# Seven block products for eight in the first layer of an expert

### Which function is being tuned?

```python
capacity = int(T / E * CAP_FACTOR)                  # T = 2048, E = 8, factor 1.25: 320 slots
probs = softmax(x @ Wr)
topk_probs, topk_experts = top_k(probs, 2)
buf = zeros((E, B, capacity, C)).at[e_flat, b_idx, pos_c].add(x_rep * keep)
h = relu(einsum('ebnc,ech->ebnh', buf, W1) + b1)    # C = 512, H = 2048
y = einsum('ebnh,ehc->ebnc', h, W2) + b2
```

### Which lines change?

With p a column group of the lower half of H and p+8 its partner in the upper half, W1 is cut into four blocks (two halves of the inner dimension by two halves of H) and a unit's tokens into four (two halves of the inner dimension by two batches). Eight block products become seven, on sums of blocks: the four sums of weights and the four of tokens are made in float32 by VectorE and split into high part and remainder like the rest. Four results of a pair of column groups are put together in PSUM (U bank: products 1, 6, 7, 4 on top of one another and read between them; V bank: 5, 3; product 2 alone) and in float32 in SBUF. TensorE's products, ScalarE's reads and VectorE's additions stand in a table of slots with a period of seven slots for a pair. The first unit stays as it was.

The float32 stage is half as large, since the sums of weights take the other half. So the weights of experts 1 to 7 are loaded twice: once for the largest magnitude, once for the cast. The plain token rows have one buffer for all units but the first, loaded when the first layer of the unit before has ended. The remainders of the first expert's W1 move from behind the last attention block into it.

```diff
+NP = HC // 2
+PERIOD = 7
+SLOT_P1, SLOT_P2, SLOT_P6, SLOT_P5, SLOT_P7, SLOT_P4, SLOT_P3 = 0, 3, 4, 6, 8, 12, 16
+SLOT_R0, SLOT_R1, SLOT_H11, SLOT_R2, SLOT_H22, SLOT_Q21, SLOT_H21, SLOT_H12 = 1, 5, 5, 9, 11, 13, 14, 18
+SLOT_C11, SLOT_L11, SLOT_C22, SLOT_L22, SLOT_L21, SLOT_C12, SLOT_L12 = 4, 6, 10, 12, 15, 17, 20
+NSLOT = PERIOD * (NP - 1) + SLOT_L12 + 1
...
+        half_h = H // 2
+        wide = half_h // 2
+        stage_q = reg_d[:, 0:4 * half_h].rearrange("p (q c h) -> p q c h", q=4, c=2)
+        w_11 = [w1s[s][:, 0:2, 0:half_h] for s in range(2)]
+        w_12 = [w1s[s][:, 2:4, 0:half_h] for s in range(2)]
+        w_22 = [w1s[s][:, 2:4, half_h:H] for s in range(2)]
+        w_s3 = [w1s[s][:, 0:2, half_h:H] for s in range(2)]
+        d16 = reg_d[:, 4 * half_h:].bitcast(F16).rearrange("p (w s c h) -> p w s c h", w=2, s=2, c=2)
+        w_s1 = [d16[:, 0, s, :, :] for s in range(2)]
+        w_s2 = [d16[:, 1, s, :, :] for s in range(2)]
+        w_s4 = [reg_e[:, 5120:5120 + half_h].bitcast(F16).rearrange("p (c h) -> p c h", c=2),
...
+            def bring(n, q, src):
+                if n == 0:
+                    sp.wait_ge(s_wlo, 6)
+                wait(sp, s_rel[q], n)
+                sp.dma_start(stage_q[:, q, :, :], src).then_inc(s_fill[q], 16)
+
+            def bring_w1(e, n, f):
+                for q in range(4):
+                    i, j = q // 2, q % 2
+                    h0 = i * half_h + f * wide
+                    bring(n + f, q, w1[e, 2 * j * P:(2 * j + 2) * P, h0:h0 + wide].rearrange("(c p) h -> p c h", p=P))
...
             def next_unit(v):
-                wait(sp, s_mm1, 2 * HC * (v - 1))
+                wait(sp, s_p3, NP * (v - 1))
                 wait_alone(sp, s_meta, v - 1)
-                wait_alone(sp, s_xt, 16 * v)
                 load_unit(v, v % 2)
...
+                bring_w1(0, fill_w1(0), 0)
+                bring_w1(0, fill_w1(0), 1)
+                for e in range(E):
+                    if e > 0:
+                        bring_w2(e, fill_w2(e), 1)
+                        load_b(e)
                     if e + 1 < E:
-                        load_w1(e + 1)
+                        bring_w1(e + 1, fill_max(e + 1, 0), 0)
+                    if e > 0:
+                        next_unit(2 * e + 1)
+                    if e + 1 < E:
+                        bring_w1(e + 1, fill_max(e + 1, 0), 1)
+                        bring_w2(e + 1, fill_max(e + 1, 1), 0)
+                        bring_w2(e + 1, fill_max(e + 1, 1), 1)
+                        bring_w1(e + 1, fill_w1(e + 1), 0)
                         next_unit(2 * e + 2)
-                        next_unit(2 * e + 3)
+                        bring_w1(e + 1, fill_w1(e + 1), 1)
+                        bring_w2(e + 1, fill_w2(e + 1), 0)
...
+                if k == SLOT_R0:
+                    wait(act, s_p1, n + 1)
+                    wait(act, s_l11, n - 1)
+                    a.activation(part_of[:, n % 2, :], u_bank, ACT.Identity, bias=ba[:, p:p + 1],
+                                 scale=HID_SHIFT).then_inc(s_r0, 1)
...
+                if k == SLOT_H11:
+                    wait(act, s_c11, n + 1)
+                    a.activation(hid[:, 0, p, 0:CAP], part_of[:, n % 2, :], ACT.Relu).then_inc(s_h11, 1)
...
+            def x_hi(v):
+
+                wait(act, s_x32, 5 * v)
+                a.activation(x_mix[:, 0:KC, :], x32[:, :, :], ACT.Copy).then_inc(s_thi, 1)
+
+            act.wait_ge(s_t2, TB * NB)
             for e in range(E):
                 for u in range(2):
                     v = 2 * e + u
-                    wait(act, s_b1s, e + 1)
-                    for i in range(2 * HC):
-                        hb, b = i // 2, i % 2
-                        wait(act, s_mm1, 2 * HC * v + i + 1)
-                        wait(act, s_hlo, 2 * HC * v + i + 1)
-                        bias = b1s[:, 2 * u + b, hb:hb + 1]
-                        src = bank_h[i % 4][:, 0:CAP]
-                        a.activation(rt[:, i % 4, :], src, ACT.Relu, bias=bias, scale=HID_SHIFT).then_inc(s_r, 1)
-                        a.activation(hid[:, 0, hb, b * CAP:(b + 1) * CAP], src, ACT.Relu, bias=bias,
-                                     scale=HID_SHIFT).then_inc(s_hhi, 1)
-                        if v == 0:
-                            last_block(i)
-                        if u == 0 and i in W2_HI[e > 0]:
-                            w_hi_quarter(e, 1, W2_HI[e > 0].index(i))
-                if e + 1 < E:
-                    w_hi(e + 1, 0)
+                    if v == 0:
+                        first_unit()
+                    else:
+                        wait(act, s_b1s, e + 1)
+                        wait(act, s_tlo, v)
+                        for t in range(NSLOT):
+                            for p in range(NP):
+                                pair_step(v, p, t - PERIOD * p)
+                            if u == 0 and t % PERIOD == 3 and t // PERIOD < 8:
+                                w2_hi(e, t // PERIOD)
+                    if u == 0 and e == 0:
+                        sums_hi(0, 0)
+                    if u == 1 and e + 1 < E:
+                        blocks_hi(e + 1, 0)
+                        sums_hi(e + 1, 0)
+                    if v + 1 < 2 * E:
+                        x_hi(v + 1)
+                    if u == 0 and e == 0:
+                        sums_hi(0, 1)
+                    if u == 1 and e + 1 < E:
+                        blocks_hi(e + 1, 1)
+                        sums_hi(e + 1, 1)
...
+                if i == 15:
+                    dve.wait_ge(s_xn, 16 * TB * NB)
+                    w_lo(0, 0, 0)
+                    w_lo(0, 0, 1)
                 if has(i, 0):
                     mix(q, j, 2)
+                if i == 15:
+                    w_lo(0, 0, 2)
+                    w_lo(0, 0, 3)
...
+                if k == SLOT_C11:
+                    wait(dve, s_r0, n + 1)
+                    wait(dve, s_p2, n + 1)
+                    v_.scalar_tensor_tensor(part_of[:, n % 2, :], bank_p2[:, 0:CAP], HID_SHIFT, part_of[:, n % 2, :],
+                                            ALU.mult, ALU.add).then_inc(s_c11, 1)
+                if k == SLOT_L11:
+                    wait(dve, s_h11, n + 1)
+                    v_.scalar_tensor_tensor(hid[:, 1, p, 0:CAP], part_of[:, n % 2, :], 0.0, hid[:, 0, p, 0:CAP],
+                                            ALU.max, ALU.subtract).then_inc(s_l11, 1)
...
+            def sums(e, f):
+
+                k0 = 4 * (2 * e + f)
+                q0, q1, q2, q3 = (stage_q[:, q, :, :] for q in range(4))
+                for q in range(4):
+                    wait(dve, s_fill[q], 16 * (fill_w1(e) + f + 1))
+                if e > 0:
+                    wait(dve, s_alo, 3 * (2 * (e - 1) + f) + 3)
+                v_.tensor_tensor(q3, q2, q3, ALU.add).then_inc(s_ssum, 1)
+                wait(dve, s_ssum, k0 + 1)
+                v_.tensor_tensor(q2, q0, q2, ALU.subtract).then_inc(s_ssum, 1)
+                wait(dve, s_ssum, k0 + 2)
+                v_.tensor_tensor(q0, q3, q0, ALU.subtract).then_inc(s_ssum, 1)
+                wait(dve, s_ssum, k0 + 3)
+                v_.tensor_tensor(q1, q1, q0, ALU.subtract).then_inc(s_ssum, 1)
...
+            def x_sums(v):
+
+                k0 = 5 * (v - 1)
+                x11, x12 = x32[:, 0:2, 0:CAP], x32[:, 0:2, CAP:UNIT]
+                x21, x22 = x32[:, 2:4, 0:CAP], x32[:, 2:4, CAP:UNIT]
+                wait(dve, s_xt, 16 * (v + 1))
+                wait(dve, s_p3, NP * (v - 1))
+                wait(dve, s_l12, NP * (v - 1))
+                v_.tensor_tensor(x32[:, :, :], x_raw[:, 0:KC, :], x_raw[:, KC:2 * KC, :], ALU.add).then_inc(s_x32, 1)
+                wait(dve, s_x32, k0 + 1)
+                v_.tensor_tensor(x11, x12, x11, ALU.subtract).then_inc(s_x32, 1)
+                wait(dve, s_x32, k0 + 2)
+                v_.tensor_tensor(x12, x22, x12, ALU.subtract).then_inc(s_x32, 1)
+                wait(dve, s_x32, k0 + 3)
+                v_.tensor_tensor(x22, x22, x11, ALU.subtract).then_inc(s_x32, 1)
+                wait(dve, s_x32, k0 + 4)
+                v_.tensor_tensor(x21, x21, x22, ALU.subtract).then_inc(s_x32, 1)
+
+            def x_lo(v):
+
+                wait(dve, s_thi, v)
+                v_.tensor_tensor(x_mix[:, KC:2 * KC, :], x32[:, :, :], x_mix[:, 0:KC, :], ALU.subtract).then_inc(s_tlo, 1)
...
+                if u == 1 and more:
+                    if t == 0:
+                        blocks_lo(e + 1, 0)
+                        sums(e + 1, 0)
+                    if t == 1:
+                        sums_lo(e + 1, 0)
+                        scale_tail(e + 1, 1)
+                        x_sums(v + 1)
+                    if t == 2:
+                        blocks_lo(e + 1, 1)
+                        sums(e + 1, 1)
+                        x_lo(v + 1)
+                    if t == 3:
+                        sums_lo(e + 1, 1)
+                    if t == 4:
```

(303 more changed lines are left out.)

123 lines of the change are left out of this document (103 added, 20 removed).

### What does the profiler show before the change?

How to read it: one execution, slowest core, us unless ns; L and a number is a source line. 1 busy time by engine, 2 the same in 40 slices (tenths; PEclk the granted TensorE clock), 3 DMA queues, 4 the chain that set the end, 5 groups by cost and what they waited for, 6 DMA issues and landing times.

```text
span 2328.7 us, 34164 instructions
## 1 busy us (share of the span) xinstructions
PE 2259.3 (97%) x13610; PEld 1266.2 (54%) x13610; DVE 1208.1 (52%) x2188; ACT 929.6 (40%) x1930; POOL 378.1 (16%) x334
## 2 busy tenths in 40 slices
PE   4899999999899999999999999999999999999997
PEld 1345455545474656556564656556464655656463
DVE  6399899889773445334343524434352444435231
ACT  4256666657261614233241514233260514234140
POOL 1014433433313020111102010100201010010101
PEclk7999999999999999999999999999999999999999
DMA  6669997665755133122405221340423134131101
GB/s 233 215 163 250 221 264 193 153 182 128 172 149 136 28 100 100 19 69 55 109 10 121 91 29 46 78 105 13 100 78 64 24 100 104 15 85 39 19 5 23
DMA packets 308768, 238.04 MB, mean 102 GB/s; under 512 B 239643, under 2 KB 239643, under 8 KB 304512
## 3 DMA queue, kind: packets, MB, share of 16 engines
q1 hardware_dynamic: 286848, 193.71, 31.8%
q0 software_dynamic: 21760, 42.14, 9.3%
HBM read 100.92 MB, written 93.01 MB: 83 GB/s over the span
## 4 chain that ended last, share of the span: by engine, by line
PE 93%; DVE 2%; ACT 2%; DMA 1%; SPq 1%; issue 1%; POOL 0%; ACTq 0%; DVEq 0%; POOLq 0%
PE bank L1505 35%; PE bank L1487 34%; PE bank L1408 20%; PE bank L1363 1%; PE bank L1330 1%; PE bank L1374 1%; ACT reg_b L795 1%; DMA reg_e<-reg_e 1%; SPq L415 0%; PE bank L1323 0%; ACT reg_c L829 0%; DVE reg_a L1224 0%; DMA reg_d<-in_wmod 0%; SPq L407 0%; DVE mxw L958 0%
## 5 line engine op out<-in xcount | busy, mean ns | idle before, releaser
L1487 PE MATMUL bank<-reg_e,reg_a 128*128 128x320 f16 x6144 | 841.7, 299 | 11.9 <-DVE reg_a L1224 9.9
L1505 PE MATMUL bank<-reg_b,reg_c 128*128 128x512 f16 x3840 | 831.7, 379 | 1.0 <-DVE reg_b L1224 1.0
L1487 PEld LDWEIGHTS bank<-reg_e,reg_a 128*128 128x128 f16 x6144 | 600.9, 98 | 251.4 <-DVE reg_a L1224 10.4
L828 ACT ACTIVATE reg_e<-bank,b1s 128x320 f32<-128x320 f32 x512 | 272.3, 532 | 1063.0 <-issue 744.1
L1505 PEld LDWEIGHTS bank<-reg_b,reg_c 128*128 128x128 f16 x3840 | 375.6, 98 | 452.0 <-issue 1.9
L1408 PE MATMUL bank<-reg_c 128*128 128x512 f16 x2304 | 511.5, 381 | 11.8 <-DMA reg_c<-reg_a 11.8
L1287 DVE TENSOR_TENSOR reg_c<-reg_e,reg_c 128x320 f16<-128x320 f32 x512 | 250.7, 491 | 373.5 <-ACT reg_c L829 371.8
L1408 PEld LDWEIGHTS bank<-reg_c 128*128 128x128 f16 x2304 | 223.7, 98 | 275.2 <-issue 20.4
L1242 DVE SCALAR_TENSOR_TENSOR reg_e<-bank,inv,reg_e 128x512 f32<-128x512 f32 x80 | 60.1, 751 | 597.4 <-PE bank L1505 597.4
L634 POOL DMA_INDIRECT out_dram<-reg_e,midx x80 | 160.7, 2009 | 1087.9 <-DVE reg_e L1246 1041.5
L829 ACT ACTIVATE reg_c<-bank,b1s 128x320 f16<-128x320 f32 x512 | 273.2, 534 | 0.0
(11 more groups left out here) (180 smaller groups left out, 1114.1 us busy)
## 6 DMA issues: line engine op xcount, KB each, us to landing
reg_d<-in_w SPq DMA_DIRECT2D x64, 1024.0 KB, 5.7
slot_rows<-zrow SPq DMA_DIRECT2D x32, 516.0 KB, 5.3
reg_b<-in_x SPq DMA_DIRECT2D x16, 1024.0 KB, 7.2
out_dram<-reg_b SPq DMA_DIRECT2D x16, 1024.0 KB, 6.1
slot_rows<-zrow SPq DMA_DIRECT2D x32, 129.0 KB, 5.0
reg_d<-in_wmod SPq DMA_DIRECT2D x4, 1024.0 KB, 14.5
reg_e<-mod_rows SPq DMA_DIRECT2D x7, 512.0 KB, 4.6
reg_e<-in_wq SPq DMA_DIRECT2D x4, 768.0 KB, 13.1
```

What stands on the lines that cost most here:

```text
L828: a.activation(rt[:, i % 4, :], src, ACT.Relu, bias=bias, scale=HID_SHIFT).then_inc(s_r, 1)
L1487: ins = mm(bank_h[i % 4][:, 0:CAP], w1s[ws][:, kc, hb * P:(hb + 1) * P], xT_of(v)[:, 4 * xs + kc, b * CAP:(b + 1) * CAP], start=kc == 0 an ...
L1505: ins = mm(bank_y[i % 2][:, :], hid[:, hs, hc, t * P:(t + 1) * P], w2s[:, ws, hc, :], start=hc == 0 and hs == 0 and ws == 0, stop=hc == HC ...
```

### How long did it take before?

| | |
|---|---|
| time, median of 3 runs | 2335.54 us (2334.1 to 2338.29) |
| time of the profiled execution | 2330.57 us |
| its span in the profile | 2328.7 us |
| granted TensorE clock, mean | 0.988 of full |
| TensorE matmuls busy | 2259.3 us, 97% of the span |
| VectorE busy | 1208.1 us, 52% |
| ScalarE busy | 929.6 us, 40% |
| GpSimd busy | 378.1 us, 16% |
| first-layer matmuls (line 1487) | 6144, 841.7 us |
| second-layer matmuls (line 1505) | 3840, 831.7 us |
| mean DMA traffic | 102 GB/s |

### Did it help?

New time over old: 0.9747, so faster.

| | before | after |
|---|---|---|
| time, median | 2334.82 us (4 runs, 2333.66 to 2338.29) | 2276.62 us (4 runs, 2273.8 to 2278.5) |
| ratio, 95% interval | | 0.9747 (0.973 to 0.9764) |
| span of the profiled execution | 2328.7 us | 2274.0 us |
| TensorE / VectorE / ScalarE busy | 97 / 52 / 40% | 96 / 72 / 46% |
| granted TensorE clock, mean | 0.988 | 0.982 |

What follows compares the result with a forecast made beforehand. The prediction took TensorE to set the expert stage's time: 2335.5 - 98 (fewer matmuls) + 9 (fill and drain) - 6 (remainders moved) = 2240.5, plus 5 for colliding loads and late outputs; it predicted 2245 us, 2230 to 2278 in 8 of 10 cases.

Steps and rivals of the forecast that it cites:

- 48 matmuls fewer in each of 15 units: First layer on TensorE: 336 matmuls instead of 384 per unit, 6.5 us less each, about 98 us over 15 units.
- filling and draining the pipeline: First layer of each unit: TensorE stalls only where the pipeline fills and drains, about 0.6 us a unit, 9 us.
- the other engines fit beside it: Per 5.7 us column pair: ScalarE's 3.3 plus about 1 us and VectorE's about 4.7 us stay off the path.
- about 45 of 52 were forecast: Beside the second layer of odd units: VectorE has about 45 us of sums, remainders and outputs in 52 us.
- The token rows, asked for only when the first layer ends: Next unit's tokens: a transposing load lands in 9.1 us, before they are needed.
- The move of the first W1 remainders: First unit's four weight remainders, 9.14 us on the path, move into the last attention block; credited with 6 us.
- the allowance of 5 us for loads that collide and late outputs: Added to the summed time, with no place in the kernel named: 5 us for colliding loads and late outputs.
- The forecast's way to the other side: VectorE's chain beside the second layer, or second weight loads, overrun some 12 us a unit: about 2390 us; slower 0.06.

### Why was the prediction right in direction and too low in time?

The time went down as forecast, but by 58 us where 90 were forecast. It lies inside the range, whose upper end was 2278 us, by 1.4 us only, and one of the four runs (2278.5 us) lay above it; that much is luck. The steady unit was priced rightly, the start was not.

**The main cause of the gain** is the 48 matmuls fewer in each of 15 units, 336 in place of 384. The prediction priced them at 6.5 us a unit, less 0.6 us for filling and draining the pipeline. In the 14 units after the first expert the traces give 86.5 us, 6.2 us a unit. The price is shown from the other side: with one product of every pair computed twice, so that a unit had 384 first-layer matmuls again, the kernel took 2370.6 us in one run, 93.9 us more than the changed one and more than the 2334.8 us of before. By its trace the 14 units after the first expert took 6.4 us more each. The Trainium skill ("TensorE: Matmul & The Clock Gate", Back-to-back issue gap) gives N/2.4 + 2.5 ns as the gap of isolated matmuls on the warm engine, 135.8 ns for 320 and 215.8 ns for 512 columns by its formula, and about 131 ns for 512 columns in a stream of weight loads and matmuls. The matmuls here are such a stream, and their traces agree with the formula and not with the 131 ns: 52.16 us / 384 = 135.8 ns before and 44.14 us / 324 = 136.2 ns after for 320 columns, 51.80 us / 240 = 215.8 ns for 512.

**That the other engines fit beside it** held for these 14 units. VectorE went from 52 to 72% of the span, ScalarE from 40 to 46%, the DMA traffic from 102 to 132 GB/s with the weights loaded twice; still TensorE was busy for 97.76 of 98 us in a unit. Beside the second layer of the second unit VectorE was busy for 44.6 of 51.8 us, where about 45 of 52 were forecast. The token rows, asked for only when the first layer ends, came in time: behind the second unit no first-layer matmul waited longer than 0.3 us.

**The move of the first W1 remainders** into the last attention block was credited with 6 us. The four pieces of 9.14 us ahead of the first expert matmul became two of 3.84 us, 5.3 us less. The matmul itself came at 633.97 us instead of 640.85 us, 6.9 us earlier, but its start differs by some 3.5 us between executions of the same program up to there, and no run moved these pieces alone.

**The step that failed** is the allowance of 5 us for loads that collide and late outputs. The prediction took the steady unit for every unit and did not look at the first expert, where the scheme starts with nothing prepared. By the two traces, the way from the first expert matmul to the second unit's second layer took 204.1 us. At the forecast 5.9 us less than the 165.4 us of before it would have been 159.5 us, so 44.6 us were lost once, about nine times the allowance. Of these, 33.8 us are idle TensorE in the 128 us from within the first unit's second layer (710 us) to the end of the second unit's first layer (before: none). 3.8 us lie in the first unit's first layer (63.75 us against 59.92 us; why it got longer stays open). By subtraction about 7 us are left, and they go with matmuls at a lower granted clock, 0.84 and 0.93 there where it was 1.00; no run isolates this part.

The runs separate two causes and a remainder:

- The first half of W1 for the sums was asked for behind the wait for the last token rows, and VectorE made the sums before it scaled the first token tile. TensorE waited 16.45 us for that output. With this one load asked for ahead of the wait, the kernel took 2264.9 us, 11.7 us less.
- In the second unit VectorE wanted the same quarter of the halved stage again two slots, 1.6 us, after it had released it, where the median load took 4.4 us; so it waited up to 4.8 us for a load, and the additions behind it held TensorE. With those pieces taken in another order, and nothing else changed, it took 2263.2 us, 13.4 us less.
- With both it took 2254.9 us, 21.7 us less; about half of the loss came back. Of the rest about 5 us lie in the first unit's first layer (65.4 us against the 59.9 us of before). The trace puts most of what is then left to VectorE's series of work that starts when the second unit's tokens are there. Scaling the outputs ahead of it changed nothing (2254.5 us): the wait moved from the fourth token tile (9.7 us) to the start of the second unit (14.1 us). That a shorter series would bring the rest is argued from the trace; no run shortened it.

The forecast's way to the other side, 12 us lost in every unit, did not happen. Its mechanism did, once, around the first expert: there VectorE's serial chain and late loads held TensorE. One of these loads was a second one, that of the first expert's W1 for the sums; the others were those for the largest magnitude of the next expert's weights, into the halved stage.

### What carries over to other kernels?

Price a change of a software pipeline twice: once in the steady unit, and once where the pipeline starts, with what each load has to wait for there; here the steady price held within 0.3 us a unit and the start cost 45 us once. When a buffer is halved and filled more often, list for each filling how long before its use the same part was released, and compare that with the time to landing (here 4.4 us): VectorE works its program in order, and here a load that came 4.07 us late for it held the addition behind it, and with it TensorE for 3.56 us. A wait that is removed in a start-up may only move; look for the series of work behind it before counting the gain.

### What did the runs show of the hardware?

TensorE's granted clock fell with the idle time of the start-up: after 16.45 us of idling, 48 matmuls of 512 columns took 11.88 us where the next tile's took 10.53 us. Over the window from 710 to 762 us the mean granted clock was 0.84, a mixture of its two levels, 1.2 and 2.4 GHz. So a wait cost more than its own length. By subtraction this made about 7 of the 45 us, an estimate that no run isolates.
